# Four attention score banks, and a convolution by 512-point transforms on halves inside the experts' block

### What does this kernel compute?

```python
h = _L0_tok_ref(x, ...)                                   # attention
h = h + _L0_attn_ref(_layernorm(h, axis=-1), ...)         # gated delta net and MLP
h = h + _L0_ffn_ref(_layernorm(h, axis=-1), ...)          # 8 experts, top 2, and a shared one
h = h + _L1_attn_ref(_layernorm(h, axis=-1), ...)         # convolution
h = h + _L1_ffn_ref(_layernorm(h, axis=-1), ...)          # low-rank MLP

# attention
logits = jnp.einsum('bhqd,bhkd->bhqk', q, k) / math.sqrt(HEAD_DIM)
attn = jax.nn.softmax(logits, axis=-1)
vals = jnp.einsum('bhqk,bhkd->bhqd', attn, v)

# convolution: y[t] = sum over s <= t of K[s] x[t - s], plus x D; t < 512
Kf = jnp.fft.rfft(K.astype(jnp.float32), n=n)
xf = jnp.fft.rfft(xt.astype(jnp.float32), n=n)
y = jnp.fft.irfft(xf * Kf, n=n)[..., :Lc]
y = y + xt * D[:, None]
```

### What was edited?

In the attention the six banks of PSUM that hold scores are dealt out anew: four for `scoresT` (one per head of a step) and two for `scores`, where there were two and four. The values product is cut into two halves of 256 queries, and each half is put behind a `scores` unit. The loads of `wout`, `bo` and the next stage's projections wait for the first shift DMA.

The convolution goes from a 1024-point to a 512-point transform: the input and the taps are cut into two halves of 256, and the two output halves are (first input half by first tap half) and (first by late taps, plus second by first). The taps' spectrum, the norm and the residual go by halves, the convolution has no block of its own any more but runs at the end of the experts' block in its PSUM banks, and the products are summed on GpSimd and VectorE. The low-rank block normalises and transposes in parts of two and two rows instead of three and one.

```diff
--- before.py
+++ after.py
@@ -29,7 +29,8 @@
 RANK = 64
 MODES = 32
 LA, LB = 32, 16
-NF = 2 * S
+HALF_S = S // 2
+NF = S
 LN_EPS, RMS_EPS = 1e-5, 1e-6
 
 
...
+    PARTS = ((0, NJ - 1), (NJ - 1, NJ), *2 * ((0, 2), (2, NJ)))
 
     def __init__(self, ctx, nc, minus_half):
         def sb(n, shape):
...
-        scores = ctx.enter_context(nc.psum_tensor("scores", [P, 4, BANK], F32))
-        scoresT = ctx.enter_context(nc.psum_tensor("scoresT", [P, 2, BANK], F32))
+        scores = ctx.enter_context(nc.psum_tensor("scores", [P, 2, BANK], F32))
+        scoresT = ctx.enter_context(nc.psum_tensor("scoresT", [P, 4, BANK], F32))
         heads = ctx.enter_context(nc.psum_tensor("heads", [P, 2, BANK], F32))
...
             fetch(sp, 1, 0)
+            sp.wait_ge(shifted[0], 2 * 16)
             sp.dma_start(wout[:, :, :], w["wout4"].rearrange("(g p) n -> p g n", p=P)).then_inc(late_in, 16)
             sp.dma_start(bo[:, :], w["bo"].partition_broadcast(P)).then_inc(late_in, 16)
...
-                    act.activation(probs[:, n % RING, i, :], scoresT[:, i % 2, :], ACT.Exp, scale=0.25)\
+                    act.activation(probs[:, n % RING, i, :], scoresT[:, i, :], ACT.Exp, scale=0.25)\
                        .then_inc(scoreT_free, 1)
...
-                    dve.tensor_reduce(maxima[:, t, 2 * p:2 * p + 2], scores[:, 2 * (u % 2):2 * (u % 2) + 2, :], AXX,
+                    dve.tensor_reduce(maxima[:, t, 2 * p:2 * p + 2], scores[:, 0:2, :], AXX,
                                       ALU.max).then_inc(score_free, 1)
...
             def unit(u):
                 p, t = u // NJ, u % NJ
-                if u < 2:
-                    pe.wait_ge(lo_done, 2 * u + 2)
-                else:
-                    pe.wait_ge(score_free, u - 1)
+                if u > 0:
+                    pe.wait_ge(score_free, u)
                 if t == 0:
                     pe.wait_ge(stacked[(p > 0) + (p > 3)], (12 if p == 0 else 4) * 16)
                 for j in range(2):
                     rows = slice(64 * j, 64 * j + ROWS)
-                    mm = pe.matmul(scores[:, 2 * (u % 2) + j, :], qstack[rows, p, t * P:(t + 1) * P],
+                    mm = pe.matmul(scores[:, j, :], qstack[rows, p, t * P:(t + 1) * P],
                                    kstack[rows, p, :], start=True, stop=True)
                 mm.then_inc(score_full, 1)
...
                 for i in (2 * pair, 2 * pair + 1):
                     p, rows = 2 * g + i // 2, slice(64 * (i % 2), 64 * (i % 2) + ROWS + 1)
                     at = 4 * n + i
-                    if at < 2:
-                        pe.wait_ge(xT_done[at], 1)
+                    if at < 4:
+                        pe.wait_ge(lo_done, at + 1)
                     else:
-                        pe.wait_ge(scoreT_free, at - 1)
-                    pe.matmul(scoresT[:, i % 2, :], kstack[rows, p, t * P:(t + 1) * P], qstack[rows, p, :],
+                        pe.wait_ge(scoreT_free, at - 3)
+                    pe.matmul(scoresT[:, i, :], kstack[rows, p, t * P:(t + 1) * P], qstack[rows, p, :],
                               start=True, stop=True).then_inc(scoreT_full, 1)
...
-            def values(n):
+            def values(n, half):
                 g, t = n // NJ, n % NJ
-                if t == 0:
+                queries = slice(half * S // 2, (half + 1) * S // 2)
+                if t == 0 and half == 0:
                     pe.wait_ge(max_done, g + 1)
                 for i in range(4):
                     pe.wait_ge(scoreT_free, 4 * n + i + 1)
-                    mm = pe.matmul(heads[32 * i:32 * i + 32, g % 2, :], vones[:, t, 4 * g + i, :],
-                                   probs[:, n % RING, i, :], start=(t == 0), stop=(t == NJ - 1))
-                mm.then_inc(heads_full if t == NJ - 1 else probs_free, 1)
+                    mm = pe.matmul(heads[32 * i:32 * i + 32, g % 2, queries], vones[:, t, 4 * g + i, :],
+                                   probs[:, n % RING, i, queries], start=(t == 0 and half == 0),
+                                   stop=(t == NJ - 1), skip_group_check=True)
+                if half == 1:
+                    mm.then_inc(heads_full if t == NJ - 1 else probs_free, 1)
...
                 scoresT_of(n, 0)
                 if i < UNITS:
                     unit(i)
+                if n > 0:
+                    values(n - 1, 0)
                 if i % 8 == 0 and i <= UNITS:
                     maxima_of(i // 8 - 1)
                 scoresT_of(n, 1)
-                if n > 0:
-                    values(n - 1)
                 if i + 1 < UNITS:
                     unit(i + 1)
+                if n > 0:
+                    values(n - 1, 1)
                 if i == UNITS + 6:
                     pe.wait_ge(late_in, 2 * 16)
                     pe.wait_ge(normed, 2)
                     pe.wait_ge(score_free, UNITS)
                     for g in range(2):
                         project_out(g, range(NJ))
-            values(STEPS - 1)
+            for half in range(2):
+                values(STEPS - 1, half)
...
         def spectrum_bank(m):
-            return ups[:, 1 - m // 2, m % 2, :].rearrange("p (a d) -> p a d", a=2)
+            return ups[:, 1 - m, :, :].rearrange("p r (i d) -> p r i d", i=2)
+
+        def fronts(i, m):
+            return ups[:, 1 - i, m, :].rearrange("p (r d) -> p r d", r=2)
+
+        def backs(j):
+            return outs[:, j // 2, j % 2, 0:D]
+
+        convolution = Convolution(ctx, nc, spectrum, norm, resid, fronts, backs)
 
         block = ctx.enter_context(nc.Block())
...
+            last_weights.cut(pool)
 
             norm.pool_root(pool, 2)
+            norm.pool_root(pool, 3)
+            for m in range(spectrum.NM):
+                convolution.first_sums(pool, m)
+            norm.pool_root(pool, 4)
...
                         high_part(e + 1)
                 silu(len(tiles) - 1)
-            spectrum.scalar_copies(act, spectrum_bank)
+            for m in range(spectrum.NM):
+                spectrum.scalar_early(act, spectrum_bank, m)
+                spectrum.scalar_turned(act, m)
...
-                def combine(e):
-                    ob[e % 2].wait_full(dve, t, e)
+                def combine(e, rows=range(NJ)):
+                    if rows[-1] < NJ - 1:
+                        dve.wait_ge(half_down, 1)
+                    else:
+                        ob[e % 2].wait_full(dve, t, e)
                     if e >= 1:
                         ob[(e - 1) % 2].wait_emptied(dve, t, e - 1)
-                    for j in range(NJ):
...
-                    ins.then_inc(ob[e % 2].free, 1)
+                    if rows[-1] < NJ - 1:
+                        ins.then_inc(half_combined, 1)
+                    else:
+                        ins.then_inc(ob[e % 2].free, 1)
...
                 hidden_low(len(tiles) - 1)
-                for e in (NX - 2, NX - 1):
-                    combine(e)
+                combine(NX - 2)
                 order.close()
+                spectrum.vector_late(dve, spectrum_bank, 0)
+                combine(NX - 1, range(0, 2))
+                dve.wait_ge(half_combined, 1)
+                norm.vector(dve, 2, resid)
+                combine(NX - 1, range(2, NJ))
                 combined()
-                normalise(1)
+                norm.vector(dve, 3, resid)
+                spectrum.vector_late(dve, spectrum_bank, 1)
+                convolution.multiply(dve, 0, 0)
+                convolution.multiply(dve, 0, 1)
+                for m in range(spectrum.NM):
+                    convolution.multiply(dve, 1, m)
+                    convolution.second_sum(dve, m)
+                convolution.to_residual(dve, 0)
+                norm.vector(dve, 4, resid)
+                convolution.to_residual(dve, 2)
...
+                        if e == NX - 1 and j == 1:
+                            mm.then_inc(half_down, 1)
...
                 hb[1].wait_emptied(pe, t, tiles[-2])
-                spectrum.products(pe, spectrum_bank, SPECTRA_EARLY)
+                spectrum.products(pe, spectrum_bank, 0)
                 down(NX - 1)
                 hb[0].wait_emptied(pe, t, tiles[-1])
-                spectrum.products(pe, spectrum_bank, SPECTRA_LATE)
+                spectrum.products(pe, spectrum_bank, 1)
+                for i in range(2):
+                    convolution.forward(pe, i)
+                for k in range(2):
+                    ob[k].wait_emptied(pe, t, NX - 1 if k == 0 else NX - 2)
+                for rows in (0, 2):
+                    for m in range(spectrum.NM):
+                        convolution.backward(pe, rows, m)
...
+    NM = HALF_S // P
     NFT = NF // P
-    HALF = NFT // 2
...
+        def shaped(ap):
+            return ap.rearrange("p c h e -> p (c h e)").rearrange("p (m i r d) -> p m i r d", m=self.NM, i=2, r=2)
+
+        self.fwd = room[:, 0, :, :].rearrange("p h e -> p (h e)").rearrange("p (k f) -> p k f", k=HALF_S // P)
```

(197 more changed lines are left out.)

91 lines of the change are left out of this document (4 added, 87 removed).

### What did one profiled run look like?

The page is one execution under the profiler, slowest core; times in us unless marked ns, Lnnn a source line. Parts: engine busy times, 40 slices in busy tenths (PEclk is TensorE's granted clock), DMA queues, the critical chain, the costliest instruction groups (busy, mean ns, idle before and its releaser), DMA issues. The chain is left out here.

```text
span 603.0 us, 8524 instructions; the slowest of 8 cores (581.2 to 603.0 us)
## 1 busy us (share of the span) xinstructions
PE 500.1 (83%) x3314; PEld 371.3 (62%) x3314; DVE 335.5 (56%) x703; ACT 253.8 (42%) x413; POOL 149.8 (25%) x96
## 2 busy tenths in 40 slices
PE   7635784687768997899889988669899999998977
PEld 4312221225756765777778878467788888897832
DVE  0863676234757885575684454832956676532520
ACT  1433539562158874342342424106645555420032
POOL 3473680887014501010010011511000300001400
PEclk8955755569559999596898999988899999999979
DMA  4687000000060128411300002004229513000001
GB/s 119 180 190 232 2 0 2 0 1 2 1 189 5 27 54 128 152 36 41 67 11 1 3 0 97 1 1 146 82 102 311 181 52 67 0 1 0 2 0 35
DMA packets 29145, 37.98 MB, mean 63 GB/s; under 512 B 13559, under 2 KB 20130, under 8 KB 28594
## 3 DMA queue, kind: packets, MB, share of 16 engines
q1 hardware_dynamic: 28738, 36.86, 22.5%
q10 hardware_dynamic: 368, 0.59, 0.3%
HBM read 32.56 MB, written 4.46 MB: 61 GB/s over the span
## 5 line engine op out<-in xcount | busy, mean ns | idle before, releaser
L682 DVE TENSOR_REDUCE maxima<-scores 128x2 f32<-128x1024 f32 x32 | 37.7, 1219 | 34.9 <-PE scores L734 34.9
L623 ACT ACTIVATE probs<-scoresT 128x512 f32<-128x512 f32 x64 | 34.9, 595 | 43.5 <-PE scoresT L759 42.2
L759 PE MATMUL scoresT<-qstack,kstack 49*128 49x512 f32 x64 | 29.0, 688 | 27.5 <-ACT probs L623 17.9
L1182 POOL TENSOR_TENSOR ro<-osum,minus_half 128x8 f32<-128x8 f32 x4 | 7.5, 1874 | 138.1 <-DVE osum L1633 138.1
L759 PEld LDWEIGHTS scoresT<-qstack,kstack 49*128 49x128 f32 x64 | 12.7, 276 | 44.9 <-ACT probs L623 28.6
L2326 DVE SCALAR_TENSOR_TENSOR pre<-m_ups,b,up 128x512 f32<-128x512 f32 (+1 forms) x27 | 20.1, 743 | 30.7 <-ACT up L2224 30.4
L2224 ACT ACTIVATE up<-m_ups,b 128x512 f32<-128x512 f32 (+1 forms) x27 | 18.5, 685 | 42.2 <-PE m_ups L2404 42.2
L734 PE MATMUL scores<-kstack,qstack 48*128 48x512 f32 x64 | 22.7, 686 | 12.5 <-DMA kstack<-staged 5.4
L734 PEld LDWEIGHTS scores<-kstack,qstack 48*128 48x128 f32 x64 | 9.4, 282 | 33.7 <-issue 18.3
L1218 ACT ACTIVATE qkvg<-g_front 128x512 f32<-128x512 f32 x32 | 18.5, 594 | 21.9 <-PE g_front L1775 14.4
L2398 PE MATMUL m_ups<-m_XT_hi,vg_hi 128*128 128x512 f32 (+1 forms) x60 | 25.4, 424 | 2.6 <-DVE pre L2326 1.8
(11 more groups left out here) (383 smaller groups left out, 1366.2 us busy)
## 6 DMA issues: line engine op xcount, KB each, us to landing
qkvg<-in_w SPq DMA_DIRECT2D x9, 704.0 KB, 5.5
late<-g_blocks SPq DMA_DIRECT2D x4, 1024.0 KB
w<-in_w2a SPq DMA_DIRECT2D x9, 256.0 KB
staged<-qk_hi SPq DMA_DIRECT2D x8, 256.0 KB, 5.5
room<-in_fwd SPq DMA_DIRECT2D x1, 2048.0 KB, 10.8
inv<-in_inv SPq DMA_DIRECT2D x1, 2048.0 KB, 15.8
staged<-qk_lo SPq DMA_DIRECT2D x4, 256.0 KB, 6.1
room<-in_Wk SPq DMA_DIRECT2D x1, 1024.0 KB, 12.4
```

The source lines that it names most:

```text
L623: act.activation(probs[:, n % RING, i, :], scoresT[:, i % 2, :], ACT.Exp, scale=0.25)\
L682: dve.tensor_reduce(maxima[:, t, 2 * p:2 * p + 2], scores[:, 2 * (u % 2):2 * (u % 2) + 2, :], AXX, ALU.max).then_inc(score_free, 1)
L759: pe.matmul(scoresT[:, i % 2, :], kstack[rows, p, t * P:(t + 1) * P], qstack[rows, p, :], start=True, stop=True).then_inc(scoreT_full, 1)
```

### What were the times without the change?

| | before |
|---|---|
| time, median of 2 runs | 604.01 us (602.68 to 605.34) |
| the profiled execution | 604.82 us |
| its span on the slowest core (core 4) | 603.0 us |
| spans of the 8 cores | 581.2 to 603.0 us |
| TensorE busy | 500.1 us, 83% |
| VectorE busy | 335.5 us, 56% |
| ScalarE busy | 253.8 us, 42% |
| GpSimd busy | 149.8 us, 25% |
| mean granted TensorE clock, core 4 | 0.845 |

### What was predicted before the run?

TensorE was taken to bound the convolution before, VectorE and the norm after. 604 less 14 (15 saved there, 1 given back in the low-rank block) less 5 (attention) made 585 us; forecast 584, range 571 to 596.

### What happened to the run time?

Faster: a run takes 3.4% less time than it did.

| | before | after |
|---|---|---|
| time, median | 603.7 us (10 runs) | 582.5 us (11 runs) |
| ratio, 95% interval | | 0.966 (0.964 to 0.969) |
| span of the slowest core | 603.0 us (core 4) | 582.9 us (core 1) |
| mean span of the 8 cores | 593.3 us | 575.6 us |
| TensorE busy on that core | 500.1 us | 477.5 us |

The account below looks back on a forecast made before the run.

Parts of the forecast that it names:

- TensorE is the bound in the convolution: End of experts' block and convolution: TensorE bounds; halves cut spectrum, forward and backward products from 42 us by about 21.
- the chain takes 26 us: From last down products to last residual row: 41 us before, some 26 after, bound by VectorE and norm; 15 us saved.
- The forecast's own terms: Convolution's chain: second half's norm 7 us behind down products, forward 3.5, VectorE's products and sums 10, last backward 1.8, residual-norm-residual 5.
- the 3.5 us for the forward transform: Convolution's chain after the change: the forward transform, between the second half's norm and VectorE's products, adds 3.5 us.
- The 1.8 us for the last backward piece: Convolution's chain after the change: the last backward piece, behind VectorE's products and sums, adds 1.8 us.
- The wider last part of the low-rank block: Low-rank block, behind the convolution: its wider last part gives 1 us of the saving back.
- the held loads take 3 us off: Attention: held loads free the shift DMA, on which TensorE waited 9.5 us; 3 us off, less what serial `scores` units cost.
- two more transposed banks bring little: Attention steps at half clock: already TensorE-bound, 23.9 busy of 26 us, so two more transposed-score banks bring little there.
- the wait behind ScalarE's tables stays: Attention: TensorE's 11.2 us wait behind ScalarE's tables remains; the attention's gain is 5 us in all.
- Two score banks take some of this back: Attention: with two score banks every unit waits for the maximum before it, taking back some gain; no separate size given.
- The other side: Gaps keep TensorE at half clock through convolution and low-rank block, serial units lengthen attention: 596 us; chance within 2% 0.18.

### Why was the prediction right, and where its steps missed?

The forecast was 584 us with 571 to 596, and the kernel took 582.5 us, 20 us or 3.4% below the kernel before. The main cause of the gain is TensorE's matmul work in the convolution, which the 512-point transform on halves cuts from about 42 to 21 us, nearly all of it at a place where TensorE was the bound. The stretch from the last down product of the experts to the convolution's last residual row fell from 40.9 to 22.4 us (means over the cores); with the same matmuls issued twice it took 35.4 us again and the kernel was 15 us slower, and with the convolution's part of the change alone it took 22.4 us and the kernel was 14 us faster than before (12 to 16).

Step by step:

- **TensorE is the bound in the convolution, and about 21 us of its work go.** Right, though not all of it was on the path. The records after the change show the spectrum's late part at 3.6 us instead of 10.6, the forward transform at 7.3 instead of 14.1, and the backward one at four times 2. One spectrum part of about 3.5 us stands ahead of the last down product in both kernels. And 3.5 of the 7 us that the late spectrum lost are work moved ahead, since three of four parts were late before and one of two is now. Issuing the matmuls twice put 16 us of work back into the stretch, and 13.0 us of time.
- **VectorE and the norm bind it after; the chain takes 26 us, so 15 us are saved.** Right in what binds, too long in its size. With VectorE's four sums for the second half left out (these rows then lack terms of their result) the stretch fell by another 2.7 us, which TensorE's matmuls would not have allowed had they been the limit. The chain was 22.4 us, and 18.5 us were saved. The forecast's own terms, 7, 3.5, 10, 1.8 and 5 us, add up to 27.3 and not to 26. On core 1 the second half's norm ended 6.3 us behind the down products (7 forecast), VectorE's products and sums took 11.0 us (about 10), and the residual rows with the norm between them 4.7 us (5). The terms that were too large are the forward transform and the last backward piece. Of the 3.5 us for the forward transform 0.6 us were left between the norm (537.1 us) and VectorE's first product (537.7 us): the first half's transform was done by then, and the second half's matmuls ran under the products. The 1.8 us for the last backward piece were nothing, since it ran under the first half's residual and norm on VectorE.
- **The wider last part of the low-rank block gives 1 us back.** Right for that part, but there was a second loss. From the last residual row to the end it took 1.8 us more in the mean, and 2.3 more with the convolution's part alone. Cores that kept the full clock there took 26.1 us before (three cores), and 27.1 to 27.2 us with the new parts behind the doubled matmuls (six cores): 1.0 us, as forecast. The rest is TensorE's clock. In the changed kernel six of the eight cores fell to about 0.5, the 1.2 GHz level, within the block's first 12 us and took 29.7 to 30.0 us; before, three did, and took 28.9 to 29.0. In the 4 us ahead of the last residual row TensorE had been busy for 4.0 us before, for 3.6 with the matmuls doubled, and for 1.9 after the change. Core 1 of the changed kernel, where the block begins at 553 us (columns: window, length, busy time of PE, PEld, DVE, ACT, POOL, granted clock, DMA share, GB/s):

```profile
550.00:554.00 4.00, 0.76 (x4) 0.34 (x2) 2.50 (x12) 0.00 (x0) 0.89 (x2) 0.95 0.00 0
554.00:558.00 4.00, 3.64 (x12) 2.67 (x12) 2.12 (x10) 2.02 (x4) 1.02 (x2) 0.50 0.00 0
```

- **In the attention the held loads take 3 us off, two more transposed banks bring little, and the wait behind ScalarE's tables stays; 5 us in all.** The sum was near, and its parts were wrong. The attention's part alone made the kernel 3.4 us faster (1.9 to 5.0). Holding the loads, in the old order, gave 1.2 us with an interval that holds zero. The 16 steps that I had called bound by TensorE, and in which I expected next to nothing, got 5.6 us shorter with the attention's part alone (4.5 with the whole change), and not with the held loads (90.4 us against 90.0). TensorE's wait for ScalarE went from 17.9 to 3.1 us, and its longest, the one behind the tables that was to stay, from 11.2 to 3.1. I had read a stretch with 92% busy, and part of the gain came from another, the 14 us in which ScalarE makes its tables: there TensorE now does 5.5 us of work instead of 2.8 on the slowest cores, and 7.9 instead of 6.2 in the mean. Between 112 and 138 us the granted clock also rose, from a mean of 0.68 over the cores to 0.72, and to 0.79 with the attention's part alone. Cores with the same granted clock there, 0.72 to 0.77, took 89.4 to 89.8 us for the steps before and 86.1 to 86.9 after, so that about 3 of the 4.5 us stand without the clock. How much the banks gave and how much the cut values product was not tried apart. Then 3.2 us (1.9 with the whole change) went at the tap products, the next work on TensorE, which wait for GpSimd's tables: a bound that I had not looked for.
- **Two score banks take some of this back.** The units do run one at a time, 2.12 us apart instead of about 1.14, and the first shift DMA was issued 4.3 us later on average. It cost nothing at the first transposed score, because that DMA was then waited for 3.4 us instead of 8.9 (means over the cores). It did make the held loads needed: without them the changed kernel was 3.6 us slower (ratios 0.972 and 0.966, whose intervals just touch), and its first transposed score 3.3 us later.
- **The other side, half clock through convolution and low-rank block, 596 us.** Part of it came. The granted clock was 1.00 from 531 to 550 us, in spite of gaps of up to 0.66 us in TensorE's work; but in the low-rank block it fell to about half on six cores, which made the block about 2.7 us longer than on cores at the full clock.

That the total came within 2 us of the forecast is in part luck: the convolution's stretch gave 18.5 us where 15 were forecast, the attention some 3.5 where 5 were, and the loss of clock behind the convolution was in no term. The two parts measured alone, 14 and 3.4 us, add up to 17.5 of the 20 us; their intervals, 14 to 21 us together, hold the whole. The profiled executions differ by 17.7 us in the mean span, with the untouched gated delta net and MLP 2.0 us longer in the second; that stage varied between the cores from 232 to 243 us before the change, and the difference was not looked into.

The Trainium skill's page "TensorE: Matmul & The Clock Gate", section "What's actually happening", states two levels of TensorE's clock, 2.4 GHz while it is kept busy and 1.2 GHz behind an idle stretch. The windows of this trace agree: granted clock 1.00 through the convolution, and 0.50 behind the stretch in which TensorE was busy for 0.76 of 4 us.

### What carries over to other kernels?

Where one engine is busy without a break on the path, work taken from it comes back one for one only until the next chain is bare: lay out that chain with its overlaps, since here 16 us of TensorE work in the stretch became 13 us of time, and work moved ahead and a border removed gave 5.5 more. Look also at the stage behind: with TensorE thinned out, six of eight cores instead of three fell to half clock there, for some 2.7 us each. A busy share read in one stretch says nothing of the stretches beside it; here the gain came in part in the stretch where ScalarE was away with its tables. And a rearrangement that delays one small DMA can make loads harmful that hardly were before, so the two are to be tried together.

### What did the runs show of the hardware?

VectorE and GpSimd slow each other when both add from SBUF. In the changed kernel a VectorE sum of two SBUF tiles took 0.86 and 1.65 us while GpSimd's sums ran, and 0.69 us once they were over; GpSimd's four took 5.40 us, and 4.95 us with VectorE's sums left out. VectorE's products, with one input in PSUM, kept their 1.22 us beside the same GpSimd sums. The Trainium skill's page "SBUF — State Buffer", section "Who interferes with whom", says that a VectorE instruction with two SBUF inputs contends with a GpSimd instruction that reads SBUF, and one with a single SBUF input does not; this trace agrees on both. So the second half's sums cost VectorE about 1.1 us more than their own length, at the place where it is the bound.

A DMA of 4 KB on ScalarE's queue was waited for 8.9 us (mean over the cores, 9.5 on the slowest) with the stacks' transfers and the weight loads in flight, and still 7.4 us (8.8 on the slowest) with the loads held back. Issued some 4 us later it was waited for 6.6 us with the loads and 3.4 us without them. So the loads cost 1.5 us in the early order and 3.2 in the late one. What remains of the early wait fits the stacks' transfers that were issued before it; no run took these away.
